# Attention chunks of 16 columns in four slots, and no edge positions behind the last node

## The diff under test

A chunk has 16 columns and there are 4 slots for it, so the ring holds 64 columns as before; there are up to 64 chunks in place of 32. GpSimd refills a slot when the chunk four before is used up, in place of two before. ScalarE has six places for exponentials in two expert blocks in place of three. Chunks that are not used are blanked in pieces of half the size, and slots 2 and 3 get a whole blank first. TensorE's and VectorE's loops over chunks test a whole group of four first. Besides, the count of edges for destinations 6250 to 6271 is set to zero before positions are summed up.

```diff
 DST_BITS = 13
-CH = 32
+CH = 16
+SLOTS = 4
 NCH = FC // CH
...
-        rec_in = carve(big_h, at, 2 * CH * RW).rearrange("p (s t c) -> p s t c", s=2, c=RW)
-        rec_out = carve(big_h, at, 2 * CH * RW).rearrange("p (s t c) -> p s t c", s=2, c=RW)
+        rec_in = carve(big_h, at, SLOTS * CH * RW).rearrange("p (s t c) -> p s t c", s=SLOTS, c=RW)
+        rec_out = carve(big_h, at, SLOTS * CH * RW).rearrange("p (s t c) -> p s t c", s=SLOTS, c=RW)
...
         bias_in = sem("bias_in")
-        fgath = [sem(f"fgath{i}") for i in range(2)]
+        fgath = [sem(f"fgath{i}") for i in range(SLOTS)]
         q_rdy, ex_done, sc_done, in_free = sem("q_rdy"), sem("ex_done"), sem("sc_done"), sem("in_free")
-        rec_st = [sem(f"rec_st{i}") for i in range(2)]
+        rec_st = [sem(f"rec_st{i}") for i in range(SLOTS)]
         mw_in, up_mm, gelu_done, dn_mm, y_ev, y_st = (sem("mw_in"), sem("up_mm"), sem("gelu_done"), sem("dn_mm"),
...
             chunks = sp.value_load(row_i[0:1, 0:1], min_val=2, max_val=NCH)
-            with sp.Fori(2, NCH) as c:
+            with sp.Fori(SLOTS, NCH) as c:
                 with sp.If(chunks <= c):
-                    sp.dma_start(rec_v[:, bass.ds(c * CH * RW, CH * RW)].rearrange("p (r n) -> p r n", n=256),
-                                 zeros[:, :].unsqueeze(1).broadcast_to([P, CH * RW // 256, 256])).then_inc(blank, 16)
+                    sp.dma_start(rec_v[:, bass.ds(c * CH * RW, CH * RW)].rearrange("p (r n) -> p r n", n=P),
+                                 zeros[:, 0:P].unsqueeze(1).broadcast_to([P, CH * RW // P, P])).then_inc(blank, 16)
                 with sp.If(chunks > c):
...
                 sp.dma_start(rec_v[0:1, s * CH * RW:s * CH * RW + RW], zeros[0:1, 0:RW]).then_inc(rec_st[s], 16)
+            for s in range(2, SLOTS):
+                sp.dma_start(rec_v[:, s * CH * RW:(s + 1) * CH * RW].rearrange("p (r n) -> p r n", n=P),
+                             zeros[:, 0:P].unsqueeze(1).broadcast_to([P, CH * RW // P, P])).then_inc(rec_st[s], 16)
             sp.wait_ge(key_end, 1)
...
             def store_records(i, s):
-                sp.wait_ge(sc_done, 2 * i + s + 1)
-                sp.dma_start(rec_v[:, bass.ds((2 * i + s) * CH * RW, CH * RW)],
+                sp.wait_ge(sc_done, SLOTS * i + s + 1)
+                sp.dma_start(rec_v[:, bass.ds((SLOTS * i + s) * CH * RW, CH * RW)],
                              rec_out[:, s, :, :].rearrange("p t c -> p (t c)")).then_inc(rec_st[s], 16)
-            sp.wait_ge(blank, 16 * (NCH - 2))
-            with sp.Fori(0, NCH // 2) as i:
-                for s in range(2):
-                    with sp.If(chunks > 2 * i + s):
+            sp.wait_ge(blank, 16 * (NCH - SLOTS))
+            with sp.Fori(0, NCH // SLOTS) as i:
+                for s in range(SLOTS):
+                    with sp.If(chunks > SLOTS * i + s):
                         store_records(i, s)
...
                 with pool.If(chunks > c):
-                    pool.wait_ge(in_free, c - 1)
-                    gather_chunk(c, c % 2)
-
-
-            pool.wait_ge(rec_st[0], 16 * (NCH // 2 + 1))
-            pool.wait_ge(rec_st[1], 16 * (NCH // 2 + 1))
+                    after(pool, in_free, c - SLOTS + 1)
+                    gather_chunk(c, c % SLOTS)
+
+
+            for s in range(SLOTS):
+                pool.wait_ge(rec_st[s], 16 * (NCH // SLOTS + 1))
             for t in range(NT):
...
-                experts(2 * i, {2: 3 * i}, False)
-                experts(2 * i + 1, {1: 3 * i + 1, 3: 3 * i + 2}, False)
+                experts(2 * i, {1: 6 * i, 2: 6 * i + 1, 3: 6 * i + 2}, False)
+                experts(2 * i + 1, {1: 6 * i + 3, 2: 6 * i + 4, 3: 6 * i + 5}, False)
...
                 two_blocks(i)
-            experts(NMB - 2, {2: 3 * NMB // 2 - 3}, False)
-            experts(NMB - 1, {1: 3 * NMB // 2 - 2, 3: 3 * NMB // 2 - 1}, True)
+            experts(NMB - 2, {1: 3 * NMB - 6, 2: 3 * NMB - 5, 3: 3 * NMB - 4}, False)
+            experts(NMB - 1, {1: 3 * NMB - 3, 2: 3 * NMB - 2, 3: 3 * NMB - 1}, True)
...
                               y_tab[s * YT * P:(s + 1) * YT * P, :].rearrange("(t p) n -> p t n", p=P)).then_inc(fy_in[s], 16)
-            with act.Fori(3 * NMB // 2, NCH) as c:
+            with act.Fori(3 * NMB, NCH) as c:
                 with act.If(chunks > c):
...
             chunks = pe.value_load(row_i[0:1, 0:1], min_val=2, max_val=NCH)
-            with pe.Fori(0, NCH // 2) as i:
-                for s in range(2):
-                    with pe.If(chunks > 2 * i + s):
-                        pe.wait_ge(sc_done, 2 * i + s + 1)
-                    with pe.If(chunks <= 2 * i + s):
-                        nc.tensor.matmul(ps[0:1, 7, 0:1], ones[0:1, 0:1], ones[0:1, 0:1], start=True, stop=True
-                                         ).then_inc(rec_st[s], 16)
+            def stored(s):
+                nc.tensor.matmul(ps[0:1, 7, 0:1], ones[0:1, 0:1], ones[0:1, 0:1], start=True, stop=True).then_inc(rec_st[s], 16)
+
+            with pe.Fori(0, NCH // SLOTS) as i:
+                with pe.If(chunks > SLOTS * i):
+                    for s in range(SLOTS):
+                        with pe.If(chunks > SLOTS * i + s):
+                            pe.wait_ge(sc_done, SLOTS * i + s + 1)
+                        with pe.If(chunks <= SLOTS * i + s):
+                            stored(s)
+                with pe.If(chunks <= SLOTS * i):
+                    for s in range(SLOTS):
+                        stored(s)
             pe.wait_ge(last_rdy, 1)
...
                 dve.wait_ge(hist_mm, FC // HIST_CH)
-                V.tensor_copy(cum[:, 0, :], ps[:, 2, 0:64]).then_inc(cum_rdy, 1)
+                step(V.tensor_copy(cum[:, 0, :], ps[:, 2, 0:64]), V.tensor_copy(cum[:, 4, 0:1], part_i[:, :]))
+                V.scalar_tensor_tensor(out=cum[:, 0, NT - 1:NT], in0=cum[:, 4, 0:1], scalar=float(N - (NT - 1) * P),
+                                       in1=cum[:, 0, NT - 1:NT], op0=ALU.is_lt, op1=ALU.mult).then_inc(cum_rdy, 1)
                 dve.wait_ge(cum_rdy, 1)
...
             chunks = dve.value_load(row_i[0:1, 0:1], min_val=2, max_val=NCH)
-            with dve.Fori(0, NCH // 2) as i:
-                for s in range(2):
-                    with dve.If(chunks > 2 * i + s):
-                        loop = Loop(chunk_dv, 0, 2 * i + s)
-                        scan_chunk(2 * i + s, s, i, lambda *ops: loop.step(per, *ops))
-                        apart(dve)
-                        assert loop.n == per, loop.n
-
+            with dve.Fori(0, NCH // SLOTS) as i:
+                with dve.If(chunks > SLOTS * i):
+                    for s in range(SLOTS):
+                        with dve.If(chunks > SLOTS * i + s):
+                            loop = Loop(chunk_dv, 0, SLOTS * i + s)
+                            scan_chunk(SLOTS * i + s, s, i, lambda *ops: loop.step(per, *ops))
+                            apart(dve)
+                            assert loop.n == per, loop.n
...
             V.tensor_copy(last[:, 1, :], run[:, HEADS:RW])
```

More of the change, by code:

```diff
@@ L149, in gnn_ffn @@
         at = HEADS * FC
-        rec_in = carve(big_h, at, 2 * CH * RW).rearrange("p (s t c) -> p s t c", s=2, c=RW)
-        at += 2 * CH * RW
-        rec_out = carve(big_h, at, 2 * CH * RW).rearrange("p (s t c) -> p s t c", s=2, c=RW)
-        at += 2 * CH * RW
-        b2_rest = carve(big_h, at - 2 * CH * RW, NE * D)[0:3].rearrange("p (e d) -> p e d", e=NE)
-        b2_part = carve(big_h, at - 2 * CH * RW + NE * D, NE * D // 2).bitcast(BF16)[0:3].rearrange("p (e d) -> p e d", e=NE)
+        rec_in = carve(big_h, at, SLOTS * CH * RW).rearrange("p (s t c) -> p s t c", s=SLOTS, c=RW)
+        at += SLOTS * CH * RW
+        rec_out = carve(big_h, at, SLOTS * CH * RW).rearrange("p (s t c) -> p s t c", s=SLOTS, c=RW)
+        at += SLOTS * CH * RW
+        b2_rest = carve(big_h, at - SLOTS * CH * RW, NE * D)[0:3].rearrange("p (e d) -> p e d", e=NE)
+        b2_part = carve(big_h, at - SLOTS * CH * RW + NE * D, NE * D // 2).bitcast(BF16)[0:3].rearrange("p (e d) -> p e d", e=NE)
         z1 = carve(big_h, at, CH * 4).rearrange("p (t h) -> p t h", h=HEADS)
@@ L171, in gnn_ffn @@
         assert at + NT * CR <= 2 * NP + P
-        diag = carve(big_h, HEADS * FC + 4 * CH * RW, 2 * NE * P).rearrange("p (s e n) -> p s e n", s=2, e=NE)
+        diag = carve(big_h, HEADS * FC + 2 * SLOTS * CH * RW, 2 * NE * P).rearrange("p (s e n) -> p s e n", s=2, e=NE)
         y_in = [carve(big_t, i * YT * NE * D, YT * NE * D) for i in range(3)] + [ring[:, :]]
```

## What the kernel has to compute

```python
M = 6250                       # nodes; edge_index: (2, 131072), drawn from 0..8191
src = concatenate([edge_index[0], loops]); dst = concatenate([edge_index[1], loops])
e = leaky_relu(a_src[src] + a_dst[dst], negative_slope=0.2)
e_max = segment_max(e, dst, num_segments=M)
ee = exp(e - e_max[dst])
denom = segment_sum(ee, dst, num_segments=M)
msg = h[src] * (ee / (denom[dst] + 1e-16))[:, :, None]
agg = segment_sum(msg, dst, num_segments=M).reshape(M, 16) + b_gat
scores = layernorm(agg, ln_gamma, ln_beta).reshape(M, 4, 4).mean(1)
...                            # top 2 of 4 experts, softmax of the two scores as gates
out = out + g[..., None] * (gelu(x @ W1[ei] + b1[ei]) @ W2[ei] + b2[ei])
```

## The kernel as it stood

| what | value |
|---|---|
| median of 3 runs | 2389.43 us (2388.25 to 2389.6) |
| the profiled execution, its own time | 2394.95 us |
| its span | 2393.2 us |
| busy: TensorE matmul / VectorE / ScalarE / GpSimd | 64% / 48% / 16% / 70% |
| chain that ended last: GpSimd / issue / VectorE / TensorE | 69% / 23% / 3% / 2% |
| of it by line: L484 / L525 / L545 / L515 | 33% / 32% / 2% / 2% |

### Its profile

One profiled execution on the slowest core, in us unless ns is written; L12 is line 12 of the kernel. 1 busy time (PEld: TensorE's weight loads), 2 busy tenths in 40 slices (PEclk: granted clock), 3 DMA queues, 4 the chain that ended last, 5 costly groups with the idle time before them and its releaser, 6 DMA issues.

```text
span 2393.2 us, 23814 instructions
## 1 busy us (share of the span) xinstructions
PE 1538.5 (64%) x6913; PEld 1112.9 (47%) x6913; DVE 1157.2 (48%) x3464; ACT 385.8 (16%) x663; POOL 1671.7 (70%) x1743
## 2 busy tenths in 40 slices
PE   7465657565344455533789999999999999500023
PEld 4354555555334454533655565656565656300012
DVE  7666766576688888732742121211112121212278
ACT  5000000000000000000333232323322333200022
POOL 1677777777777777777577777777777777777550
PEclk9566576767656666655889999999999999855556
DMA  6431111111122222111442222222222222371256
GB/s 202 111 95 51 53 52 51 53 51 53 51 63 56 55 55 61 52 51 50 97 135 48 54 47 54 47 54 47 54 47 54 47 54 47 80 238 23 31 182 221
DMA packets 144800, 175.02 MB, mean 73 GB/s; under 512 B 61142, under 2 KB 113506, under 8 KB 144589
## 3 DMA queue, kind: packets, MB, share of 16 engines
q0 software_dynamic: 55424, 65.19, 12.8%
q1 hardware_dynamic: 72813, 66.78, 8.9%
q10 hardware_dynamic: 16480, 42.08, 5.2%
HBM read 115.13 MB, written 59.31 MB: 73 GB/s over the span
## 4 chain that ended last, share of the span: by engine, by line
POOL 69%; issue 23%; DVE 3%; PE 2%; DMA 1%; ACT 1%; POOLq 0%; DVEq 0%; SPq 0%; ACTq 0%
POOL ring L484 33%; POOL big_h L525 32%; POOL big_h L545 2%; POOL adst_edge L515 2%; DVE big_x L1661 1%; DMA big_t<-y_tab 1%; PE ps L946 1%; PE ps L789 0%; DMA hp_tab<-hp_sb 0%; DVE big_h L1111 0%; PE ps L779 0%; PE ps L797 0%; DVE iota_row L1074 0%; DMA big_h<-rec_tab,e_idx 0%; ACT big_t L575 0%
## 5 line engine op out<-in xcount | busy, mean ns | idle before, releaser
L484 POOL DMA_INDIRECT ring<-hp_tab,g_cols x832 | 797.2, 958 | 327.6 <-issue 265.9
L525 POOL DMA_INDIRECT big_h<-src_tab,s_src x800 | 768.8, 961 | 243.9 <-issue 243.9
L873 PE MATMUL ps<-ring 128*128 128x128 f32 x1664 | 380.2, 421 | 491.7 <-issue 378.3
L873 PEld LDWEIGHTS ps<-ring 128*128 128x128 f32 x1664 | 355.9, 325 | 510.4 <-issue 477.2
L993 PE MATMUL ps<-big_x 128*112 128x256 f32 x1792 | 438.7, 388 | 0.0
L1498 DVE TENSOR_TENSOR big_h<-big_h 128x128 f32<-128x128 f32 x25 | 7.7, 308 | 795.6 <-DMA big_h<-src_tab,s_src 795.6
L981 PE MATMUL ps<-big_t,big_x 128*128 (+1 forms) x896 | 362.2, 559 | 29.0 <-ACT big_x L675 19.9
L993 PEld LDWEIGHTS ps<-big_x 128*112 128x112 f32 x1792 | 303.2, 177 | 93.8 <-issue 21.2
L981 PEld LDWEIGHTS ps<-big_t,big_x 128*128 128x128 f32 x896 | 170.3, 195 | 188.5 <-issue 179.5
L1179 DVE TENSOR_SCALAR ring<-iota_row,g_cols 128x128 f32<-128x128 f32 x832 | 223.3, 366 | 1.3 <-issue 1.0
L675 ACT ACTIVATE big_x<-ps,b1m 128x448 f32<-128x448 f32 x224 | 135.5, 634 | 129.6 <-PE ps L981 128.7
(11 more groups left out here) (304 smaller groups left out, 1374.2 us busy)
## 6 DMA issues: line engine op xcount, KB each, us to landing
y_tab<-ring ACTq DMA_DIRECT2D x14, 1792.0 KB
ring<-hp_tab,g_cols POOLq DMA_INDIRECT x832
big_h<-src_tab,s_src POOLq DMA_INDIRECT x800
big_t<-y_tab SPq DMA_DIRECT2D x6, 2048.0 KB, 10.9
rec_tab<-big_h SPq DMA_DIRECT2D x25, 384.0 KB
big_x<-x SPq DMA_DIRECT2D x7, 896.0 KB, 11.4
big_x<-x_tab ACTq DMA_DIRECT2D x1, 6272.0 KB, 32.8
big_t<-y_tab ACTq DMA_DIRECT2D x3, 2048.0 KB, 23.8
```

The source lines that it names most:

```text
L484: pool.indirect_dma_start(out=g_ring[:, g % 2, j, :], out_offset=None, in_=hp_tab, in_offset=bass.IndirectOffsetOnAxis(ap=srcT[:, g, j:j + ...
L525: pool.indirect_dma_start(out=rec_in[:, s, j, :], out_offset=None, in_=src_tab, in_offset=bass.IndirectOffsetOnAxis(ap=s_src[:, c * CH + j ...
L873: mm = nc.tensor.matmul(ps[:, s, 0:P], g_ring[:, s, j, :], oh_ring[:, s, j, :], start=(j == 0), stop=(j == ET - 1))
```

## A guess before measuring

GpSimd's issue of 800 one-column gathers was taken to set the time from about 1222 to 2235 us; 2389.4 - 20.0 + 5 = 2374.4, so about 2374 us, range 2366 to 2381.

## Timing with the edit

Run time went down by 0.92%.

The changed kernel takes 2366.44 us (median of 4 runs, 2366.29 to 2369.05) against 2389.23 us for the kernel before (4 runs, 2388.25 to 2389.6). The ratio is 0.9908, 95% interval 0.9891 to 0.9925: 22.8 us less by the medians.

The account below looks back on a forecast made before the run.

Parts of the forecast that it names:

- The main cause: GpSimd's attention gathers: chunks of 16 round to 784 columns, not 800; 16 gathers less at 1.25 us take off 20.0 us.
- one term of the sum: GpSimd's gathers slowed beside VectorE's scans: 49 chunks at 0.3 us in place of 25 at 0.4, 5 us back.
- one was too small: After the last gather: shorter scans perhaps 1 us less, TensorE's marks from 7 to 15 perhaps 1 us more; these cancel.
- the strongest rival: GpSimd's chunk branches: 24 extra at 1.22 us give back 29 us, ending at 2398 us; slower had chance 0.02.
- The exponentials cost nothing: ScalarE and the expert blocks: they do not end last, so the exponentials' new places cost nothing.
- Four slots "give a freedom that nobody waits for": GpSimd's attention gathers: GpSimd waits for nothing but its own issue, so four slots free nobody.
- The mask is free: First phase: the mask's two VectorE operations lie beside GpSimd's edge gathers and cost nothing.

## Looking back

### Why the prediction was right, and where a step failed

The forecast was 2374 us within 2366 to 2381, faster with a chance of 0.93. The kernel took 2366.44 us. That is inside the range by 0.4 us, less than its own runs are apart (2366.29 to 2369.05), so that the range held is partly luck. The main cause was named rightly; one term of the sum had the wrong sign, one was too small, and the strongest rival rested on a row that was misread.

**The main cause: 784 gathers in place of 800.** In the attention phase GpSimd issues one gather every 1.25 us and waits for nobody, and VectorE waits for it. By an estimate from uniform destinations about 781 columns hold edges that count; chunks of 32 round that up to 800, chunks of 16 to 784, and the traces show 800 and 784 gathers. The prediction put this at 16 x 1.25 = 20.0 us. The old kernel with its old chunks and slots, but 16 gathers left out of its last chunk and VectorE's loop ended there, ran at 0.9901 of the time before, like the whole change at 0.9908; the changed kernel with one chunk more, so 800 columns, went back to 0.998. Put back, the 16 gathers cost 17 us; left out alone, they save 24 us. So they carry the gain of 22.8 us or all but about 5 us of it.

**The step that failed: 5 us given back by more chunks.** The prediction took the gathers' excess over 1.25 us, put it at 0.4 us a chunk with scans of 32 columns, guessed 0.3 us for scans of half the length, and multiplied by 49 chunks. The old price was about right, the new one was not. From the first to the last gather the excess is 1011.5 - 799 x 1.25 = 12.8 us before and 988.8 - 783 x 1.25 = 10.0 us after. About 4 us of each lie in the first twenty gathers, where the profile shows periods of up to 2.3 us (2.85 in one kernel). The table has what lies behind them in five kernels, with the gathers that took over 1.00 us (the median is 0.95):

| kernel | gathers over 1.00 us | in how many chunks | excess, us | a chunk, us |
|---|---|---|---|---|
| before: 25 chunks, 800 gathers | 51 | 24 | 8.8 | 0.35 |
| before, 16 gathers left out | 50 | 24 | 5.9 | 0.24 |
| changed: 49 chunks, 784 gathers | 15 | 12 | 5.6 | 0.11 |
| changed, one chunk more, 800 gathers | 17 | 12 | 4.9 | 0.10 |
| changed, without the mask | 10 | 8 | 2.4 | 0.05 |

These rows of the kernel before, and behind them some of the changed kernel, show gathers beside the scans of a chunk:

```profile
1795.78 3.99 DVE L1515 TENSOR_TENSOR_SCAN big_h<-big_h,run 128x32 f32<-128x32 f32 x20
...
1796.99 1.15 POOL L525 DMA_INDIRECT big_h<-src_tab,s_src  x1 [0.30 <-issue]
1798.45 1.03 POOL L525 DMA_INDIRECT big_h<-src_tab,s_src  x1 [0.30 <-issue]
```

```profile
1790.06 3.30 DVE L1527 TENSOR_TENSOR_SCAN big_h<-big_h,run 128x16 f32<-128x16 f32 x20
1790.71 0.95 POOL L529 DMA_INDIRECT big_h<-src_tab,s_src  x1 [0.30 <-issue]
...
1791.96 0.96 POOL L529 DMA_INDIRECT big_h<-src_tab,s_src  x1 [0.30 <-issue]
```

So a chunk with scans of half the length costs about 0.1 us and not 0.3, and 49 of them cost less than 25 of the old ones: the gathers' stretch shrank by 22.7 us, 2.7 more than 16 x 1.25. The term was not +5 but about -3 us. The excess differs by 3 us between executions with equal chunks, so the sign of this last figure is not certain; that nothing was given back is. Why shorter scans disturb fewer gathers stays open: VectorE is busy longer in that stretch than before (379 us beside 230). The Trainium skill, GPSIMD Engine Reference, section Specifications, says that GpSimd's access to SBUF is shared with VectorE and contends with VectorE instructions that have two SBUF inputs. The traces agree as far as that every gather over 1.00 us in the table lies beside VectorE's work, most beside the scans, which have two inputs. But in the kernel before 117 others lie beside VectorE's work and are not over 1.00 us.

**The end of the phase: small, but it does not cancel.** A shorter last chunk was put at -1 us and TensorE's marks for unused chunks at +1. The last chunk on VectorE, first operation to last, went from 8.3 us (2236.58 to 2244.84) to 6.7 us (2209.32 to 2216.01). The marks went from 7 to 15 but took 4.3 us (2216.70 to 2220.99) beside 4.4 (2245.53 to 2249.97), since each of the three whole unused groups of four took only some 0.9 us. The stretch from the last gather to the first node gather shrank by 1.8 us. The wrong sign of the chunks' term (7.7 us with what was measured) and this one together make up the 8 us by which the forecast was too high, within a few us of noise.

**The exponentials cost nothing: right, though their number doubled.** ScalarE loads a table for an exponential among its Gelus and another one back. These rows of the changed kernel's view of lines show it, 42 loads for each where the trace before has 21:

```profile
L679 ACT ACT_TABLE_LOAD x42 | 53.9, 1283 | 0.8
L673 ACT ACT_TABLE_LOAD x42 | 53.9, 1283 | 0.7
...
L673 ACT ACTIVATE big_h<-big_h 128x128 f32<-128x128 f32 x49 | 15.2, 309 | 386.5 <-DVE big_h L1519 353.3 <-issue 33.2
```

That is 2 x 21 x 1.283 = 54 us more, about what ScalarE's busy time grew by (51 us); ScalarE still idled 353.3 us for chunks to come. These rows show one switch back to the Gelus:

```profile
1789.19 0.31 ACT L673 ACTIVATE big_h<-big_h 128x128 f32<-128x128 f32 x1 [0.36 <-DVE big_h L1519]
...
1789.52 1.28 ACT L679 ACT_TABLE_LOAD   x1
...
1790.81 2.41 ACT L679 ACTIVATE big_x<-ps,b1m 128x448 f32<-128x448 f32 x4
```

In the Trainium skill, ScalarE: Activation LUTs, section What ACT_TABLE_LOAD costs, the load is given as about 1283 ns, and the trace agrees to the nanosecond. The page adds a drain of about 1380 ns, about 2.66 us for a switch. Here the trace differs: the load starts 0.02 us behind the exponential and the Gelu 0.01 us behind the load, 1.31 us in all. TensorE idled 151 us ahead of its first mark at 2216.7 us, so it was done with the experts at about 2066 us, 141 us before the last gather.

**The way to the slower side rested on a misread row.** The prediction feared 1.22 us for each of 24 more branches in GpSimd's program, 29 us in all. It gave 2398 us for that; with its own +5 us kept, its sum would have been 2403.7. But the step of 1.22 us is not a branch: it is the one read of the number of chunks (L535, a TENSOR_LOAD), once in the kernel. The branches at L537 take 0.03 to 0.05 us:

```profile
L535 POOLq TENSOR_LOAD <-row_i x1: 1217/1217/1217, 1291.5 to 1291.5; - x1
```

```profile
L537 POOLq COMPARE_BRANCH  x30: 34/34/50, 1292.9 to 2221.3; - x30
```

(Duration in ns, least, median and most, then first and last start in us.) The changed kernel's 62 branches take 34 to 50 ns as well, and the longest idle time ahead of any of its 784 attention gathers is 0.3 us.

**Four slots "give a freedom that nobody waits for": right against the old ring, and no more.** Old chunks in two slots of 32 columns run as fast per gather as new ones in four of 16. But two slots of 16 took 11 us more than four, 10 of them in six pauses of GpSimd that are no wait for a slot. The prediction had no word for such a thing.

**The mask is free within what was measured:** the kernel without it ran at 0.9894 of the time before, beside 0.9908 with it, with intervals that overlap.

### What to carry to other kernels

When one engine issues the same instruction hundreds of times and waits for nobody, count what the data need against what the rounding issues: here about 781 columns were needed, 800 issued, and each column too many cost 1.25 us. Work that a finer grain adds on engines with idle time (54 us of table loads, some 100 us on VectorE) is free as long as those engines still wait for the bound one. A small price read beside long operations need not hold for shorter ones: scans of half the length left about a third of it, not three quarters. And before a duration in a chain of waits is called the price of a branch, ask its line for the operation and for how often it stands there.

### What the runs showed of the hardware

Halving a scan takes only a sixth off it. 500 scans of 32 columns kept VectorE busy for 100.0 us on the page before, 0.200 us each; 980 scans of 16 columns for 161.8 us, 0.165 us each. The rows' means of one (287 and 248 ns) are longer, since scans in a row overlap:

```profile
L1515 DVE TENSOR_TENSOR_SCAN big_h<-big_h,run 128x32 f32<-128x32 f32 x500 | 100.0, 287 | 0.9
```

```profile
L1527 DVE TENSOR_TENSOR_SCAN big_h<-big_h,run 128x16 f32<-128x16 f32 x980 | 161.8, 248 | 1.7
```

GpSimd can pause for about 2 us between two gathers, at a regular distance of 112 gathers. All seven kernels of this case do so seven times in the first layer's gathers, whose ring has two slots of 8 columns in each; over the usual idle time of 0.3 us that is 7 x 1.8 = 13 us of the kernel before. In the attention gathers only the two kernels with two slots of 16 columns have the pauses; the same chunks in four slots, or chunks of 32 in two, have none there. Eight more instructions ahead did not move them, and their cause is open. They appear as "issue", so a view of waits that names no engine is not yet proof that an engine runs freely: the longest single idle time in that view (2.0 to 2.2 us in place of 0.3) is what gives them away.
